# Third output stage turns its own rows, a gate of eight wide products, and search counts spaced by columns, in a four-layer transformer on one core

### What is the reference?

```python
x = x + _L1_xattn_ref(_layernorm(x), ctx, ctx, fside, fside, mask, fside2, ...)
x = x + _L1_ffn_ref(_layernorm(x), gate_w, gate_b, ew1, ew3, ew2, sw1, sw3, sw2)

def _L1_ffn_ref(flat, ...):                       # flat: 2048 x 256
    logits = flat @ gate_w                        # 2048 x 16
    scores = softmax(logits) + gate_b
    _, topi = top_k(scores, 2)
    ...                                           # each expert keeps the 320 chosen tokens
    idxs, ys = vmap(per_expert)(...)              # with the largest logits, swiglu 256-512-256
    out = zeros_like(flat).at[idxs].add(ys)
    shared = vmap(swiglu)(sw1, sw3, sw2)          # two shared experts, 256-512-256
    return out + shared.mean(0)
```

### What was edited?

1. The third output stage gets `zT`. It uses two banks instead of four for the attention rows and two new ones, `tz`, for its normalised rows: after the products of batch 2, PE turns batch 0's rows of `z`, after those of batch 3 batch 1's, then batches 2 and 3, each after a wait for the four tiles of the batch (`s_z`). ACT copies the banks to `zT`, which lies in the memory of `V`; `V` is kept to the end. `turn_rows` is gone from the next block.
2. The gate keeps `gate_w` (16 columns) as the stationary operand and streams `zT` past in products of 512 columns: one per batch and slab, eight in all, the four batches writing to four strips of 32 partitions of one PSUM bank, which DVE has set to zero. ACT copies the bank to SBUF and four transposes bring tokens back to partitions.
3. `between` is called after every product of the shared expert, from batch 0 on, with its number of columns. `turn` is issued when 15 x 512 columns have passed, the first count 8 x 512 columns later, each further one 1280 columns after the one before, always at the first product that reaches the sum. What is left at the end is issued there.

```diff
+TURN_AT = 15 * S
+COUNT_AFTER = 8 * S
+COUNT_EVERY = 2 * S + S // 2
...
+            banks = 4 if zT is None else 2
+            bank = self.ps("tp", [P, banks, 512], ctx)
...
+                tz = self.ps("tz", [P, 2, 512], ctx)
...
+                    def turn_normal(b):
+                        eng.wait_ge(s_z, (b + 1) * ST)
+                        for k in range(KD):
+                            n = b * KD + k
+                            need(eng, s_ez, n - 1)
+                            for j in range(ST):
+                                ins = eng.transpose(tz[:, n % 2, j * P:(j + 1) * P], z[:, b * ST + j, k * P:(k + 1) * P], self.ident[:])
+                            ins.then_inc(s_tz, 1)
...
+                        if zT is not None and b >= 2:
+                            turn_normal(b - 2)
+                    if zT is not None:
+                        turn_normal(B - 2)
+                        turn_normal(B - 1)
...
+                    if zT is not None:
+                        take_normal(0)
                     deviations(B - 2)
+                    if zT is not None:
+                        take_normal(1)
                     deviations(B - 1)
+                    if zT is not None:
+                        take_normal(B - 2)
+                        take_normal(B - 1)
...
-                turn_rows, take_rows, s_zT = self.turn_rows(block, ctx, pt, 2, z[:, :, 0:D], zT)
...
+                    done, due, pending = [0], [TURN_AT], [turn] + counts
+                    def between(columns):
+                        done[0] += columns
+                        if pending and done[0] >= due[0]:
+                            pending.pop(0)(eng)
+                            due[0] = done[0] + (COUNT_AFTER if len(pending) == len(counts) else COUNT_EVERY)
-                    turn_rows(eng)
-                    eng.wait_ge(s_zT, KD * B)
                     choose(eng)
-                    shared(eng, range(0, 1), lambda: None)
-                    counts[:0] = [lambda eng: None] * 3 + [turn]
-                    shared(eng, range(1, B), between)
+                    shared(eng, between)
...
             eng.wait_ge(s_w, 32)
-            for n in range(NT):
-                for k in range(KD):
-                    ins = eng.matmul(pt[:, 0, n * E1:(n + 1) * E1], zT[:, k, n * P:(n + 1) * P], gw[:, k, :],
+            eng.wait_ge(s_z, 1)
+            for k in range(KD):
+                for b in range(B):
+                    ins = eng.matmul(pt[b * STRIP:b * STRIP + E1, 1, :], gw[:, k, :], zT[:, k, b * S:(b + 1) * S],
                                      start=(k == 0), stop=(k == KD - 1))
+            ins.then_inc(s_lt, 1)
+            eng.wait_ge(s_lc, 1)
+            for j in range(ST):
+                ins = eng.transpose(pt[:, 0, j * P:(j + 1) * P], turned[:, j * P:(j + 1) * P], self.ident[:])
             ins.then_inc(s_l, 1)
...
+            eng.wait_ge(s_lt, 1)
+            eng.copy(turned, pt[:, 1, :]).then_inc(s_lc, 1)
...
+            eng.memset(pt[:, 1, :], 0.0).then_inc(s_z, 1)
...
-                        if w is w1:
-                            between()
-                    ins.then_inc(s_h, 1)
-                    between()
+                            if w is w3 and k == KD - 1:
+                                ins.then_inc(s_h, 1)
+                            between(S)
...
+            zT = p.V[:].rearrange("p h t d -> p (h t d)")[:, 0:KD * N].rearrange("p (k n) -> p k n", k=KD)
+            p.output(Z, True, p.x, p.x, Z, zT=zT)
```

More of the change, by code:

```diff
@@ L970, in deviations, with take_normal @@
                         eng.activation(rs[:, rows], rs[:, rows], ACT.Sqrt).then_inc(s_dev, 1)
+                    def take_normal(b):
+                        for k in range(KD):
+                            n = b * KD + k
+                            eng.wait_ge(s_tz, n + 1)
+                            eng.copy(zT[:, k, b * S:(b + 1) * S], tz[:, n % 2, :]).then_inc(s_ez, 1)
                     for b in range(B):
@@ L976, in _ @@
                             need(eng, s_y, (b - 1) * ST)
-                            eng.copy(OT[:, b % 2, k, :], bank[:, n % 4, :]).then_inc(s_ev, 1)
+                            eng.copy(OT[:, b % 2, k, :], bank[:, n % banks, :]).then_inc(s_ev, 1)
                         if b >= 2:
                             deviations(b - 2)
+                    if zT is not None:
+                        take_normal(0)
                     deviations(B - 2)
+                    if zT is not None:
+                        take_normal(1)
                     deviations(B - 1)
+                    if zT is not None:
+                        take_normal(B - 2)
+                        take_normal(B - 1)
                 @block.vector
@@ L1004, in scale @@
                             for n in rows:
-                                eng.tensor_scalar(z[:, n, :], dst[:, n, :], mv[:, n, 0:1], rs[:, n:n + 1], ALU.subtract, ALU.mult)
+                                ins = eng.tensor_scalar(z[:, n, :], dst[:, n, :], mv[:, n, 0:1], rs[:, n:n + 1], ALU.subtract, ALU.mult)
+                                if zT is not None:
+                                    ins.then_inc(s_z, 1)
                             return
@@ L1603, in top2_gate @@
         grouped = self.sb("grouped", [P, 2, 2, P], ctx=ctx)
+        turned = grouped[:].rearrange("p x h t -> p (x h t)")
+        s_z, s_lt, s_lc = (self.sem(n, ctx) for n in ("s_z", "s_lt", "s_lc"))
         def per_token(a):
@@ L1887, in down, with tensor @@
                                      start=(m == 0), stop=(m == MF - 1))
-                    if m == MF // 2:
-                        between()
[L1890 to L1894, removed]
+                    if m == MF - 1:
+                        ins.then_inc(s_y, 1)
+                    between(D)
+        def tensor(eng, between):
+            for c in range(B):
                 if c == 0:
@@ L2282, in build @@
             p.place_experts(ctx)
-            with ExitStack() as inner:
-                zT = p.sb("zT", [P, KD, N], ctx=inner)
-                p.route_and_share(p.x, p.Z, zT, w_k, oh, scatter, XS2, YS2, common)
+            p.route_and_share(p.x, p.Z, zT, w_k, oh, scatter, XS2, YS2, common)
             p.experts(XS2, YS2, common, p.x)
             p.combine_top2(w_k, YS2, p.x)
+        early.close()
 _TRANSPOSED = ("L0_xattn_Wq", "L0_xattn_Wk", "L0_xattn_Wv", "L0_xattn_Wo", "L1_xattn_Wq", "L1_xattn_Wk", "L1_xattn_Wv",
```

26 lines of the change are left out of this document (9 added, 17 removed).

### What did one profiled run look like?

One profiled execution on the slowest core, in us unless ns is written; L12 is line 12 of the kernel. 1 busy time (PEld: TensorE's weight loads), 2 busy tenths in 40 slices (PEclk: granted clock), 3 DMA queues, 4 the chain that ended last, 5 costly groups with the idle time before them and its releaser, 6 DMA issues. The chain is left out here.

```text
span 1727.6 us, 24474 instructions
## 1 busy us (share of the span) xinstructions
PE 1544.7 (89%) x8348; PEld 1029.0 (60%) x8348; DVE 1075.6 (62%) x2687; ACT 839.0 (49%) x1340; POOL 493.1 (29%) x325
## 2 busy tenths in 40 slices
PE   7899999989999996599956899899898999999992
PEld 5566666666544444499934555555564557777771
DVE  5799999655878749356576888888723530222223
ACT  4688888633666662322227777777322121111110
POOL 0212110013000000311108999999022143111110
PEclk9999999999999998899978999999979999999996
DMA  7455522015443304667566888987060012245334
GB/s 249 165 162 148 153 87 66 21 66 179 108 112 103 99 26 153 235 224 251 199 228 228 308 278 295 307 298 268 1 220 1 0 46 83 81 136 180 131 113 158
DMA packets 139208, 266.20 MB, mean 154 GB/s; under 512 B 25296, under 2 KB 69840, under 8 KB 129744
## 3 DMA queue, kind: packets, MB, share of 16 engines
q1 hardware_dynamic: 132896, 249.55, 43.7%
q0 software_dynamic: 5136, 14.06, 2.2%
q10 hardware_dynamic: 1056, 1.05, 0.2%
HBM read 206.98 MB, written 57.60 MB: 153 GB/s over the span
## 5 line engine op out<-in xcount | busy, mean ns | idle before, releaser
L687 DVE CUSTOM_DVE_ANT_0 X<-pS,M 128x512 f32<-128x512 f32 x512 | 340.7, 689 | 60.7 <-POOL M L614 39.0
L637 PE MATMUL pT<-ident,X 128*128 128x128 f32 x2048 | 305.5, 272 | 2.7 <-ACT PT L725 2.7
L628 PE MATMUL pS<-k,q 65*128 65x512 f32 (+1 forms) x512 | 253.9, 496 | 47.2 <-DVE mx L687 33.9
L614 POOL TENSOR_TENSOR M<-C,M 128x2048 f32<-128x2048 f32 x63 | 286.2, 4584 | 7.0 <-DMA M<-in_fside_Bx16xSxS 6.6
L637 PEld LDWEIGHTS pT<-ident,X 128*128 128x128 f32 x2048 | 254.0, 140 | 42.4 <-issue 3.6
L484 PE MATMUL pO<-PT,V 128*17 128x512 f32 x1536 | 200.6, 598 | 1.0 <-ACT OT L918 1.0
L628 PEld LDWEIGHTS pS<-k,q 65*128 65x128 f32 (+1 forms) x512 | 97.9, 191 | 165.8 <-DVE mx L687 101.9
L888 DVE TENSOR_REDUCE nm<-pS 128x1 fp32r<-128x512 f32 x256 | 163.8, 686 | 39.1 <-PE pS L828 28.6
L715 ACT ACTIVATE X<-X,nm 128x512 f32<-128x512 f32 x256 | 164.0, 712 | 24.6 <-POOL nm L597 24.4
L715 ACT ACTIVATE X<-X,mx 128x512 f32<-128x512 f32 x256 | 165.2, 716 | 3.5 <-DVE mx L687 3.1
L699 DVE COPY PT<-pT 128x1024 f32<-128x1024 f32 x128 | 156.1, 1220 | 6.7 <-PE pT L637 6.7
(11 more groups left out here) (313 smaller groups left out, 2156.9 us busy)
## 6 DMA issues: line engine op xcount, KB each, us to landing
M<-in_fside_Bx16xSxS SPq DMA_DIRECT2D x64, 1024.0 KB, 7.2
w<-in_L_ffn_ew SPq DMA_DIRECT2D x48, 512.0 KB, 5.4
w<-in_L_ffn_W SPq DMA_DIRECT2D x23, 1024.0 KB, 5.4
q<-q_stacks SPq DMA_DIRECT2D x192, 64.0 KB, 3.6
k<-k_stacks SPq DMA_DIRECT2D x128, 64.0 KB, 2.9
xs<-top_in SPq DMA_DIRECT2D x51, 128.5 KB, 2.4
k_stacks<-hi SPq DMA_DIRECT2D x24, 256.0 KB, 2.4
q_stacks<-hi SPq DMA_DIRECT2D x24, 256.0 KB, 2.0
```

The source lines that it names most:

```text
L614: eng.tensor_tensor(M[:, slot], C[:, b % 2], M[:, slot], ALU.subtract).then_inc(s_m, 1)
L628: eng.matmul(pS[:, qt % 2, :], of, by, start=True, stop=True).then_inc(s_s, 1)
L637: ins = eng.transpose(pT[:, kt, qt * P:(qt + 1) * P], X[:, t % 3, qt, kt * P:(kt + 1) * P], self.ident[:])
L687: eng.tensor_tensor_reduce(X[:, i % 3, qt, :], pS[:, qt % 2, :], M[:, slot, qt, :], 2.0 if not per_group else 1.0, HIGHEST if not per_grou ...
```

### How fast was the old version?

| | us |
|---|---|
| median of 3 runs | 1729.81 (1726.76 to 1733.6) |
| profiled execution | 1729.34 |
| its span, first to last instruction | 1727.6 |
| mean granted TensorE clock | 0.958 |

### What was predicted before the run?

PE was taken to end the block, with SP's chain only 6.3 us shorter. The block ends 13.7 us earlier, less 1.7 for the clock: 12.0 us off 1729.8 gives 1718 us (own range 1714 to 1721; stated range 1711 to 1724).

### What happened to the run time?

Run time went down by 0.52%.

The changed kernel takes 1718.94 us (median; 1716.77 to 1722.11) against 1729.77 before: a ratio of 0.9948 with a 95% interval of 0.9931 to 0.9965. The profiled execution took 1717.3, its span is 1715.4 us.

A forecast was written before the change was run, and what follows sets the result against it.

The forecast's parts named there:

- The bound: Block's end: PE ended it, SP's chain only 6.3 us shorter; now SP ends 2.5 us after PE, 13.7 us earlier.
- Rival (a): PE still ends the block, or its clock recovers sooner: gain 16.0 up to 18.5 us, 1711 to 1714; chance 0.15.
- The start: Shared expert: PE waits for all shared weights, the last landing 12.3 us after the block's start, so starts at 1268.1.
- Rival (e): Whole block: all of it is won, 20 us and the waits, 1705 to 1709; chance 0.04.
- Rival (f): Shared weights land 10.1 instead of 12.3 us into the block, 2.2 us better: 1716; chance 0.04.
- low clock at the shared expert, loss: Shared expert's start: PE comes from a wait again, so low clock stays, 2.5 us lost (0 to 3.4).
- the waits at longer steps: Counts: PE waits at the longer steps between the two searches and at their end, 1.1 us together (0 to 2.3).
- up to turn back: Shared expert's start to `positions`: 96 up and 57 down products, counts, `turn`, waits and low clock, 122.4 us.
- behind the seam, loss to the clock: Experts' start: after PE idles some 3 us, half of 3.4 us is lost, 1.7 (0 to 3.4).
- (b): Gain mostly eaten by gate strips in series at low clock or waiting counts: 4 to 8 us, 1722 to 1726; chance 0.18.
- (c): Counts come earlier but the chain ends as before, dispatches some 6 us or more slower: 1727 to 1731; chance 0.04.
- (d): Slower: first count, forecast at 1290.8, starts the search after 1304; at 1314 the time is about 1738; chance 0.04.

The follow-up runs named there:

- run 6: The changed kernel with 1536 instead of 1280 columns from one count to the next: 1722.0 us, ratio 0.9959 to the kernel before.
- run 7: The changed kernel with `turn` issued after 11 instead of 15 x 512 columns: 1715.6 us, ratio 0.9912 to the kernel before.
- run 8: The changed kernel with 12 of SP's 16 row loads (experts 1 to 3) moved to the next block: 1713.9 us, ratio 0.9913 to the kernel before.
- Run 5: The changed kernel with PE waiting only for the up weights before the shared expert, for the down weights later: 1716.8 us, ratio 0.9932 to the kernel before.
- run 3: The changed kernel without part 1, rows turned at the head of the block: 1717.8 us, ratio 0.9930 to the kernel before.
- run 11: Run 10 without part 1, rows turned at the head of the block: 1708.4 us, ratio 0.9879 to the kernel before.
- run 10: Run 9 with the gate's loads and the up weights issued in the output stage: 1706.7 us, ratio 0.9863 to the kernel before.
- run 12: The kernel before the change with the two edits of run 9: 1728.8 us, ratio 0.9998 to the kernel before.
- run 9: The changed kernel with the edits of run 5 and run 8 together: 1709.9 us, ratio 0.9881 to the kernel before.
- run 2: The kernel before with only the spaced counts of the change (part 3): 1724.4 us, ratio 0.9972 to the kernel before.

### Why was the prediction right?

**The bound.** The step on which the sum turned, that PE's winnings count only as far as the chain through SP is earlier too, held: PE won 16.0 us of the seam's end by my working and the block 13.7; measured 17.0 (1449.95 - 1231.01 against 1465.22 - 1229.29) and 14.7. Runs 6, 7 and 8 show it from three sides. Rival (a) fails with them.

**The start.** 12.3 us from the block's first issue to the landing, taken from the earlier trace rows, came out as 12.3. Run 5 shows that this term was real. Rival (e) falls with it. Rival (f) had 10.1, and the landing in both traces decides against it. The Trainium skill's fit behind it (DMA: Bandwidth & Descriptors, section Anatomy of one DMA — SWDGE (gpsimd) path) is of one DMA that GpSimd issues, while these five loads are SP's, with more queued behind them; the 12.3 tells against my use of the fit, not against the page.

**The terms one by one.**

| term, us | forecast | measured |
|---|---|---|
| start of the block, later by | 2.2 | 3.05 |
| in it: last turn with its copies | 1.8 (1.7 to 2.6) | 2.64, at the low clock |
| in it: two banks instead of four | 0.4 | 0.34 |
| end of the gate, into the block | 8.6 | 8.8 |
| low clock at the shared expert, loss | 2.5 | 1.9 (4.0 us at 0.53) |
| a count on PE | 0.31 | 0.28 (2.85 between two, less six instructions of 0.429) |
| the waits at longer steps | 1.1 | 1.0 |
| up to turn back | 122.4 | 120.5 |
| up to PE's end | 181.1 | 179.3 |
| turn back to SP's end | 61.2 | 61.0 |
| behind the seam, loss to the clock | 1.7 | 0.8 (1.3 against the mean of the nine short waits) |

**The sum, and what was luck in it.** The seam is 14.7 us shorter where I had the block's end at 13.7, by misses of opposite sign: the shared expert began 4.8 us earlier and not 5.65, because the last turn found the clock low, and the turn back followed it 1.9 us sooner than I had it. The two profiled executions differ by 12.0 (12.2 by their spans), my very figure, and that is chance: seam and rest make 13.9, and the 1.7 us ahead of the seam, which no part touches, went the other way. Between the medians it is 10.8, by the interval 6.0 to 11.9, so the 12.0 stands at the edge; the median gain, 0.52%, is just past the half per cent that I thought could be told, and the interval reaches to both sides of it. The reason that I gave for the low clock at the shared expert was half wrong: "again" after a wait is not what the earlier trace rows shows. Before, PE came from a gate without a pause, in which the clock had fallen; in the change it comes from a wait of 3.51 us. That both left a like stretch at half clock is luck.

**The others.** (b): the 16 products took 3.61 us, 0.226 each at the low clock, twice the 0.113 of the earlier trace rows; nothing ran in series. (c): the dispatches took no longer. (d): the first count came 62.1 us into the seam, where I had 61.5.

**What it lacked.** I asked of each part what it costs, not whether the kernel without it would be slower. For part 1 that question has another answer than for parts 2 and 3: run 3 shows that nothing is lost without it. And I called the turn in the block 7.55 us of removed time, without the clock that this work brings up for what comes after; runs 3 and 11 showed that.

### What carries over to other kernels?

Before work is moved off the head of a block, look for the load that this work was covering: the gain ends where the load lands, and a finer wait (only for what the first products read) or an earlier issue may be worth more than the move. Small products that stand among large ones, waiting for another engine's loop, can be spaced by the work that passes between them, a little more than the other engine's step (wider cost 4 us here, narrower was not run); but where their last result feeds a long tail (dispatch, wait, loads), it is the tail's end that decides, and loads that the next block could issue do not belong to it. Costs and savings of a part should be taken against the kernel without that part, since two parts can be covered by the same wait.

### What did the runs show of the hardware that I had not expected?

Turning rows on an otherwise idle TensorE is not lost time for its clock: in run 11 the granted clock was 0.50 up to 1260.2 us, through most of the 32 transposes of 128x128, and 1.00 in the gate behind them, so that the same 16 products took 1.91 us instead of the 3.61 of run 10. Being busy does not by itself hold it up: in run 12 it was 1.00 in the first 2.7 us of the gate of narrow products and 0.52 in the 8.3 us after, though PE worked without a pause. The head of the output stage began at low clock in five of fourteen profiles, with part 1 (7, 9, 10) and without (2, 3), for 1.2 to 1.6 us each; a difference of that size between two profiles says nothing of an edit.
